# Context loads issued by ScalarE into six slots, three column maxima taken through TensorE instead of GpSimd, and every second tile of x of the first batch quantised by ScalarE

## The chip, the cores and the metric

One NeuronCore of one Trainium2 chip. The metric is the device time of one launch in microseconds (us), median of several runs; smaller is better. TensorE is called PE, VectorE DVE, ScalarE ACT, GpSimd POOL and SyncE SP, as the profile does.

## The reference

Two blocks over x of 2 x 1024 x 2048 float32, each with a residual:

```
q(v, s, z) = (clip(round(v / s + z), 0, 255) - z) * s
x = x + q(layernorm(x)) @ q(ctx_4096)                 # ctx_4096: 2 x 2048 x 2048
h = layernorm(x)
dots  = softmax(h @ centroids.T / 0.1)                # 64 centroids
hits  = dots > 0.01
query_sel, cluster_sel = any over clusters, any over rows
row_sel = cluster_sel[assignments]
x = x + where(query_sel[:, None] & row_sel[None, :], h @ weight.T + bias, 0)
```

The scales are 8/255 and the zero points 128, so quantised values are whole numbers from 0 to 255. Both batches together share cluster_sel.

## The kernel before

One Bass program with hand-written waits on semaphores, one instruction list per engine. Everything is held transposed (features on the partitions), 128 features to a tile, so y = x + attention has 16 tiles n of 128 x 1024 for each of the two batches.

**Batch 0, quantising.** Rows of x come in 16 tiles t of 128 x 2048 (`load_x`, four in flight in the free half of XY): 0 to 7 belong to batch 0, 8 to 15 to batch 1. For each tile DVE takes mean and variance (`stats`, `variance`), ACT the root (`root`), DVE the inverse (`inverse_root`) and then `to_u8` writes the 8-bit values into one of two buffers xu; PE turns the pairs of bytes over (`transposes`), ACT spreads them out as float16 (`place_q1T`), and for batch 1 ACT also sums the bytes of each row (`byte_sum`). `to_u8(t)` of batch 1 waits for the byte sum of tile t - 2, whose buffer it overwrites. The context comes as 16 tiles T per batch, each in two halves of 512 KB, into one staging buffer RC (`load_ctx`, issued by SP); ACT quantises them into one of four slots (`quant_ctx`). SP issues all loads in one fixed order, so a load that waits holds up those behind it.

**Batch 0, attention.** For the first four n the work is cut into quarters of two row tiles (`quarter`), interleaved with the transposes of the next pair. From n = 4 on, `attention(0, n)` is two groups of 16 matmuls of 512 columns; between them stand the transposes of the row tiles of batch 1. DVE adds the result to y (`add_group`), POOL sums y over n for the mean (`add_sum`).

**Batch 1, attention.** `attention(1, n)` runs while the layernorm of batch 0 goes on beside it. First half, n = 0 to 7: DVE subtracts the mean from two tiles of y per n (`centre`), ACT squares them (`square`), POOL sums the squares (`add_square`), DVE adds the attention and sums it (`add_sum`). Then PE sums the squares over the partitions (`variance`), and in the second half DVE and ACT scale the rows and split them into a high and a low float16 (`scale_rows`, `high`, `low`).

**Maxima.** The centroids and each of the 16 weight tiles o are split into float16 parts too, by a power of two taken from the largest magnitude. DVE takes the largest of each partition (`max_w`), POOL the largest over the partitions (`over_partitions`, a PARTITION_ALL_REDUCE), DVE the scale (`scale_chain`), ACT the high part (`high_w`), DVE the low part (`low_w`). Then PE can run `dense(o, g)`: 48 matmuls of 512 columns for each of four column groups.

**After attention.** The logits of batch 0 are taken (`logits0`), dense(0, 0), dense(0, 1), dense(1, 0) and dense(1, 1) run while the same mean and variance work is done for batch 1, now with the squares summed by POOL for ten tiles and by DVE for six. `variance(1)` stands in the middle of dense(1, 1). After the logits and the selection the rest is dense for o = 2 to 15, four groups each, with weights, masks and output stores beside it.

Names the text uses: `peaks`, the change's tile for a maximum; `wst`, the small tile with the maxima and scales; L numbers are lines of the kernel before. Two places that a sentence can't say:

```
            def over_partitions(o, s):
                wait(pool, wmax_ready, o + 1)
                pool.partition_all_reduce(wst[:, s, 1:2], wst[:, s, 0:1], P, bass.bass_isa.ReduceOp.max).then_inc(wall_ready, 1)
...
            pool.wait_ge(cmax_ready, 1)
            pool.partition_all_reduce(wst[:, 2, 1:2], wst[:, 2, 0:1], P, bass.bass_isa.ReduceOp.max).then_inc(call_ready, 1)
```

Of the kernel before, what the change touches and what calls it, by code (L numbers as in the profile page):

```python
# [39 lines left out]
def bass_xattn_ffn(nc, x, xT, ctx_t, params, w_t, cent_t, bias_t, assign_b, out_t):  # L40
# [15 lines left out]
    with ExitStack() as ctx:  # L56
# [3 lines left out]
        def sem(name):  # L60
# [93 lines left out]
        rdiag = TT[1].rearrange("p (t m) -> p t m", m=P)  # L154
        rs = sb("rs", [P, 5, MT], F32)
# [16 lines left out]
        def spot(t):  # L172
            return t % 3 if t < MT else 2 * (1 - t % 2)

        (x_in0, x_in1, c_in0, c_in1, par_in, xt_in0, xt_in1, misc_in, asg_in, cent_in, w_in0, w_in1, stats_in, stats_saved,
         stored0, stored1) = [sem(n) for n in (
            "x_in0 x_in1 c_in0 c_in1 par_in xt_in0 xt_in1 misc_in asg_in cent_in w_in0 w_in1 stats_in stats_saved "
            "stored0 stored1").split()]
        x_in, c_in, w_in, stored = [x_in0, x_in1], [c_in0, c_in1], [w_in0, w_in1], [stored0, stored1]
        xt_in = [xt_in0, xt_in1]  # L180
        consts, const_step, const_ready = [sem(n) for n in "consts const_step const_ready".split()]
        stat_step, var_ready, root_ready, rstd_step, inv_ready, u8_ready, xq_ready, tp_ready, q1_ready = [
            sem(n) for n in "stat_step var_ready root_ready rstd_step inv_ready u8_ready xq_ready tp_ready q1_ready".split()]
# [14 lines left out]
        waited = sem("waited")  # L198
        low_zero, sums_ready, byte_sums, shift_step, mcol_ready, true_ready = [
# [13 lines left out]
        qb_bank = [5, 5, 0, 1]  # L213

# [23 lines left out]

        def apart(eng, value):


            if not isinstance(value, int):
                eng.sem_inc(waited)
# [8 lines left out]
        def _(sp):  # L252
            def load_x(t, s):

                wait(sp, u8_ready, t - XR + 1)
                apart(sp, t)

                wait(sp, x_in[s], 8 * (t - s))
                apart(sp, t)
                sp.dma_start(xs(t), x[bass.ts(t, P), :].rearrange("p (h m) -> p h m", h=2)).then_inc(x_in[s], 16)  # L260

            def load_ctx(T):
                for h in range(2):

# [13 lines left out]
            for j in range(PEEL):  # L278
                load_x(2 * j, 0)
                load_x(2 * j + 1, 1)  # L280
                if j == 0:
                    load_ctx(0)
# [1185 lines left out]
```

## Time and profile before

| | us |
|---|---|
| runs of the kernel before | 1063.75, 1065.47, 1067.26 (median 1065.47) |
| the profiled execution, its own time | 1066.8 |
| span of its profile | 1064.8 |
| busy in the span: PE, DVE, ACT, POOL | 960.6, 623.2, 287.3, 184.7 |
| attention(0, 4), the first whole one, begins on PE | 73.4 |
| batch 1 begins on PE | 159.5 |
| sums of squares of batch 0 (`variance(0)`) begin on PE | 248.1 |
| sums of squares of batch 1 (`variance(1)`) begin on PE | 401.2 |
| dense for o = 2 begins on PE | 477.1 |

The profile is of one execution. The span runs from the first to the last instruction; the 2.0 us between it and the execution's own time lie outside it. Idle time of an engine counts only where others wait for it. "issue" in a row is time in which an engine waited for nothing that the profile shows.

### The profile page before, as it was taken

The page shows a single profiled execution, that of the slowest core. Times are in us where ns is not written, and L with a number is a line of the kernel's source. Part 1 is how long each engine was busy: PE and PEld are TensorE (multiplying, and loading weights), DVE is VectorE, ACT ScalarE, POOL GpSimd, SP SyncE. Part 2 cuts the span into 40 slices and gives each one's busy share as a digit, 9 for nine tenths or more (in the row PEclk, how much of TensorE's full clock was granted, in tenths as well). Part 3 has the DMA queues.
Part 4 walks back from the last instruction along what each step waited for, and adds up shares of the span by engine and source line. Part 5 has one row for each costly group of instructions (what it writes and reads, how often), then busy time and mean ns, then how long its engine had stood idle before and what let it go on. Part 6 is the DMA issues. An engine that isn't in the chain of part 4 may idle for free.

```text
span 1064.8 us, 14128 instructions
## 1 busy us (share of the span) xinstructions
PE 960.6 (90%) x5220; PEld 466.4 (44%) x5220; DVE 623.2 (59%) x928; ACT 287.3 (27%) x289; POOL 184.7 (17%) x106
## 2 busy tenths in 40 slices
PE   1889998698887558979999999999999999999998
PEld 1664443244354225634444444444444444444443
DVE  6976545395996499868854344355254353443433
ACT  3546673455433153422201101101011011011000
POOL 1024331563332276700000000000000000000000
PEclk9999998898998888989999999999999999999999
DMA  8959863564531000102301201111011021010000
GB/s 310 323 198 317 314 219 105 172 203 154 208 108 40 22 18 1 50 40 72 117 30 59 69 20 69 34 55 69 20 69 59 30 69 59 30 59 30 20 30 30
DMA packets 32500, 103.82 MB, mean 98 GB/s; under 512 B 5584, under 2 KB 5584, under 8 KB 30288
## 3 DMA queue, kind: packets, MB, share of 16 engines
q1 hardware_dynamic: 32336, 103.32, 27.6%
q8 instruction: 24, 0.39, 0.2%
q0 software_dynamic: 128, 0.02, 0.1%
q14 instruction: 12, 0.10, 0.1%
HBM read 86.53 MB, written 16.79 MB: 97 GB/s over the span
## 4 chain that ended last, share of the span: by engine, by line
PE 71%; DVE 11%; issue 9%; ACT 4%; POOL 3%; DMA 1%; DVEq 1%; SPq 0%; ACTq 0%; POOLq 0%
PE ps L1355 19%; PE ps L1356 19%; PE ps L1357 19%; PE ps L1186 14%; DVE XY L856 4%; POOL acc L433 3%; DVE RX L851 2%; ACT XY L493 2%; DVE XY L810 1%; DMA RC<-in_ctx_t 1%; DVE XY L777 1%; PE ps L1231 1%; ACT RX L525 1%; ACT RQ L503 1%; DVE RX L820 1%
## 5 line engine op out<-in xcount | busy, mean ns | idle before, releaser
L1355 PE MATMUL ps<-XY,R 128*128 128x512 f16 x1024 | 391.0, 382 | 22.6 <-DVE R L979 20.3
L1356 PE MATMUL ps<-XY,R 128*128 128x512 f16 x1024 | 390.8, 382 | 0.0
L1357 PE MATMUL ps<-XY,R 128*128 128x512 f16 x1024 | 390.4, 381 | 0.0
L1125 DVE TENSOR_TENSOR acc<-acc,RQ 128x512 f32<-128x512 f32 x63 | 43.4, 689 | 248.5 <-ACT acc L674 248.5
L674 ACT ACTIVATE acc<-ps,rsel,osc 128x512 f32<-128x512 f32 x63 | 48.6, 777 | 475.1 <-PE ps L1357 440.8
L1355 PEld LDWEIGHTS ps<-XY,R 128*128 128x128 f16 x1024 | 100.8, 98 | 144.0 <-DVE R L979 13.6
L1357 PEld LDWEIGHTS ps<-XY,R 128*128 128x128 f16 x1024 | 100.8, 98 | 122.6 <-issue 3.2
L1356 PEld LDWEIGHTS ps<-XY,R 128*128 128x128 f16 x1024 | 100.7, 98 | 119.6 <-issue 2.8
L1186 PE MATMUL ps<-R,RQ 128*128 128x512 f16 x512 | 118.4, 393 | 23.0 <-ACT RQ L503 15.1
L388 POOL PARTITION_ALL_REDUCE wst<-wst x16 | 8.5, 534 | 505.0 <-DVE wst L975 469.7
L1186 PEld LDWEIGHTS ps<-R,RQ 128*128 128x128 f16 x512 | 51.0, 101 | 89.9 <-issue 24.7
L1186 PE MATMUL ps<-XY,RQ 128*128 128x512 f16 (+1 forms) x320 | 62.2, 359 | 14.8 <-ACT XY L493 8.8
L777 DVE SCALAR_TENSOR_TENSOR XY<-ps,cst,XY 128x512 f32 (+1 forms) x64 | 46.1, 746 | 49.9 <-PE ps L1186 49.4
L433 POOL TENSOR_TENSOR acc<-acc,RX 128x1024 f32<-128x1024 f32 x24 | 65.8, 2742 | 50.3 <-issue 32.8
L503 ACT ACTIVATE RQ<-RC,par,cst 128x1024 uint8<-128x1024 f32 x48 | 57.6, 1233 | 18.3 <-DMA RC<-in_ctx_t 16.6
L1186 PE MATMUL ps<-XY,RX 128*128 128x512 f16 (+1 forms) x320 | 57.5, 336 | 0.0
L810 DVE TENSOR_TENSOR XY<-XY,RX 128x1024 f32<-128x1024 f32 (+1 forms) x32 | 53.3, 1712 | 0.0
L525 ACT ACTIVATE RX<-XY 128x1024 f32<-128x1024 f32 (+1 forms) x32 | 33.6, 1054 | 67.4 <-POOL acc L433 45.7
L1186 PEld LDWEIGHTS ps<-XY,RQ 128*128 128x128 f16 x320 | 33.3, 106 | 41.2 <-ACT XY L493 9.2
L856 DVE TENSOR_TENSOR XY<-RX,XY 128x1024 f32 (+1 forms) x28 | 49.7, 1774 | 0.2 <-ACT XY L530 0.2
L1128 DVE TENSOR_TENSOR RQ<-RQ,acc 128x512 f32<-128x512 f32 x63 | 43.6, 692 | 6.6
L1112 DVE SCALAR_TENSOR_TENSOR RQ<-RQ,RX 128x512 f32<-128x512 f32 x64 | 44.3, 692 | 2.2
(170 smaller groups left out, 845.6 us busy)
## 6 DMA issues: line engine op xcount, KB each, us to landing
RC<-in_ctx_t SPq DMA_DIRECT2D x64, 512.0 KB, 4.7
XY<-in_x SPq DMA_DIRECT2D x16, 1024.0 KB, 7.5
XY<-in_xT SPq DMA_DIRECT2D x32, 512.0 KB, 6.4
out_t<-RQ SPq DMA_DIRECT2D x64, 256.0 KB, 2.3
RC<-in_w_t SPq DMA_DIRECT2D x8, 1024.0 KB, 5.0
R<-in_w_t SPq DMA_DIRECT2D x8, 1024.0 KB, 5.2
RX<-row_stats SPq DMA_DIRECT2D x1, 2048.0 KB, 8.4
RX<-in_cent_t SPq DMA_DIRECT2D x1, 512.0 KB, 3.9
```

What stands on the lines that cost most here:

```text
L433: pool.tensor_tensor(acc0[:, :], acc0[:, :], TT[s], ALU.add).then_inc(accp_ready, 1)
L503: act.activation(q2_low[slot][:, KH * h:KH * (h + 1), :], ctx_f[h], ACT.Identity, scale=col(INV_S2), bias=par[:, 3:4]).then_inc(q2_ready, 1)
L525: act.activation(TT[s], XY[:, j, b * MB:(b + 1) * MB], ACT.Square).then_inc(sq_ready, 1)
L674: act.activation(t_out[g % 2], ps[banks[s][g]][:, :], ACT.Identity, scale=osc[:, s, :], bias=bcol(o)).then_inc(masked_ready, 1)
L777: dve.scalar_tensor_tensor(out=yv, in0=ps[bank][:, :], scalar=col(S12T), in1=yv, op0=ALU.mult, op1=ALU.add).then_inc(y_ready, 1)
L810: dve.tensor_tensor(v, v, MR, ALU.subtract).then_inc(xc_ready, 1)
L856: dve.tensor_tensor(XYh[:, j, (2 * b + 1) * MB:(2 * b + 2) * MB], XN[s], XYh[:, j, 2 * b * MB:(2 * b + 1) * MB], ALU.subtract).then_inc(lo ...
L1112: dve.scalar_tensor_tensor(out=u, in0=u, scalar=1.0 / XN_SCALE, in1=mean_std[:, 1, g * G:(g + 1) * G], op0=ALU.mult, op1=ALU.mult).then_in ...
L1186: last = pe.matmul(acc, qt[:, k, :], q1T(b, k)[:, m], start=(k == 0 and not frac), stop=(k == NK - 1))
L1355: pe.matmul(acc, w_hi[s][:, k, :], hi, start=(k == 0), stop=False)
L1356: pe.matmul(acc, w_hi[s][:, k, :], lo, start=False, stop=False)
L1357: return pe.matmul(acc, w_lo[s][:, k, :], hi, start=False, stop=(k == NK - 1))
```

## The change

- **Context loads.** `load_ctx` goes from SP to ACT: `quant_ctx(T)` quantises both halves of T and then issues both loads of T + 1. The slots become six: the two new ones lie in xq and in RX. SP keeps the loads of x (four semaphores, no order with the context any more), of xT and of the weights. POOL clears two more slots at the start.
- **Order in batch 0.** The quarters are reordered so that the transposes of a pair of tiles stand earlier; the value that picks the branch is read before the first transposes. The loops of batch 0 on PE, DVE, ACT and SP are written out, with the quantising of T two slots further ahead (`refill`) and before `byte_sum`.
- **Odd tiles.** `odd_u8`: the tiles t = 1, 3, 5, 7 are quantised by ACT, the even ones by DVE.
- **Maxima.** For the centroids and the weight tiles 0 and 1 POOL has no part any more: DVE spreads the partition maxima over a diagonal (`peak_diagonal`), PE adds them over the partitions into every row (`peak_rows`, one float32 matmul of 128 columns), DVE takes the largest and scales it (`peak_everywhere`). From o = 2 on POOL does it as before.

```
-        q2 = [q2_a[:, 0], q2_a[:, 1], q2_b[:, 0], q2_b[:, 1]]
+        slots = [RQ[:, 0:2 * D], RQ[:, 2 * D:4 * D], RX[:, 4 * D:6 * D], RX[:, 6 * D:8 * D], xq[:, :].bitcast(U8), RX[:, 2 * D:4 * D]]
+        q2 = [b.bitcast(F16).rearrange("p (k n) -> p k n", k=NK) for b in slots]
...
 sp:
+            for t in range(2 * PEEL):
+                load_x(t)
+                if t >= PEEL:
+                    load_xT(0, t - PEEL, t % 2)
...
+            for t in range(MT + 2, 2 * MT):
+                for p in range(2):
+                    n = 2 * (t - MT) + p
+                    load_xT(0, n, p)
+                load_x(t)
             wait(sp, tp_ready, 2 * MT)
             sp.dma_start(TT[0], cent_t.rearrange("p k c -> p (k c)")).then_inc(cent_in, 16)
...
 pool:
-            pool.wait_ge(cmax_ready, 1)
-            pool.partition_all_reduce(wst[:, 2, 1:2], wst[:, 2, 0:1], P, bass.bass_isa.ReduceOp.max).then_inc(call_ready, 1)
...
-            over_partitions(0, 0)
             save_mean(1)
             for j in pool_tiles:
-                if j == 4:
-                    over_partitions(1, 1)
                 add_square(1, j, j % 2, first=(j == 0))
...
 act:
+            def load_ctx(T):
+                for h in range(2):
+                    wait(act, q2_ready, 2 * T - 1 + h)
+                    apart(act, T)
+                    act.dma_start(ctx_f[h], ctx_all[T, h]).then_inc(c_in[h], 16)
+
+            def quant_ctx(T, slot, free, more=True):
...
+                if more:
+                    load_ctx(T + 1)
+
+            def odd_u8(t):
+                act.wait_ge(inv_ready, t + 1)
+                wait(act, tp_ready, t - 1)
+                act.activation(xu[1].rearrange("p (m e) -> p e m", e=2), xs(t), ACT.Identity,
+                               scale=vst[:, 6, 1:2], bias=vst[:, 8, 1:2]).then_inc(odd_u8_ready, 1)
...
             quant_ctx(0, 0, 0)
+            root(0, 0, 2)
+            odd_u8(1)
             for j in range(PEEL):
                 place_q1T(0, 2 * j, 2 * j, spot(2 * j))
                 place_q1T(0, 2 * j + 1, 2 * j + 1, spot(2 * j + 1))
+                root(2 * j + 2, 0, 2 if j < PEEL - 1 else 1)
+                quant_ctx(j + 1, j + 1, 0)
+                if j < PEEL - 1:
+                    odd_u8(2 * j + 3)
+            quant_ctx(PEEL + 1, PEEL + 1, 0)
             root(MT + 1, 1)
...
+            for i in range(1, MT):
+                if i < MT - 1:
+                    root(MT + i + 1, 1 - i % 2)
+                refill(2 * i + 4)
+                place_q1T(1, MT + i - 1, i - 1, spot(MT + i - 1))
+                refill(2 * i + 5)
+                byte_sum(MT + i - 1, i - 1, 1 - i % 2)
...
 dve:
+            def peak_diagonal(slot):
+                n = (slot + 1) % 3
+                dve.wait_ge(peak_step, 3 * n + 1)
+                dve.tensor_scalar(peaks, ident[:, :], wst[:, slot, 0:1], None, ALU.mult).then_inc(peak_ready, 1)
+
+            def peak_everywhere(slot):
+                n = (slot + 1) % 3
+                dve.wait_ge(peaks_out, n + 1)
+                dve.tensor_reduce(wst[:, slot, 1:2], ps[peak_bank[n]][:, P:2 * P], AX.X, ALU.max).then_inc(peak_step, 1)
+                dve.wait_ge(peak_step, 3 * n + 2)
+                dve.tensor_scalar(wst[:, slot, 1:2], wst[:, slot, 1:2], float(D), None, ALU.mult).then_inc(peak_step, 1)
...
 pe:
+            def peak_rows(n):
+                pe.wait_ge(peak_ready, n + 1)
+                pe.matmul(ps[peak_bank[n]][:, P:2 * P], onesN[:, :], peaks, start=True, stop=True).then_inc(peaks_out, 1)
...
-                attention(1, 0, 0, 0, frac, between=lambda: mean(0, 6, 0))
+                attention(1, 0, 0, 0, frac, between=lambda: (peak_rows(0), mean(0, 6, 0)))
...
-            logits0(mid=lambda: mean(1, 3, 0))
+            logits0(mid=lambda: (peak_rows(1), mean(1, 3, 0)))
             pe.wait_ge(wlo_ready, 1)
             pe.wait_ge(mu_ready, 2 * GB)
-            for g in range(GB):
-                dense(0, g)
+            dense(0, 0, mid={NK // 2: lambda: peak_rows(2)})
+            dense(0, 1)
```

On POOL, between the last sum of y of batch 0 and the first sums of squares, this stood before (acc is the running sum, L421 the maximum of the centroids, ISA an instruction that the list does not name):

```order
L421 ISA
L421 ISA wst<-wst 128x1 [waits cmax_ready]
L394 DMA row_stats<-true_mean 128x8x1 [waits true_ready]
L427 COPY acc<-RX 128x1024 [waits sq_ready]
L433 ISA
L433 TENSOR_TENSOR acc<-acc,RX 128x1024 [waits accp_ready,sq_ready] x3
```

The same place in the change:

```order
L388 REGISTER_ALU
L388 COMPARE_AND_BRANCH
L365 DMA row_stats<-true_mean 128x8x1 [waits true_ready]
L396 COPY acc<-RX 128x1024 [waits sq_ready]
L402 TENSOR_TENSOR acc<-acc,RX 128x1024 [waits accp_ready,sq_ready] x3
```

The maximum is gone, and with it the unnamed instruction ahead of it and the one ahead of the first sum of squares. The two maxima of weight tiles 0 and 1 stood in the same way, each with such a pair, and are gone likewise.

On ACT, one tile's step of batch 0 before (RC is the staging buffer, RX and RQ hold slots, R the placed tile, cu takes the byte sum's unused output); the loop is written for two steps:

```order
L482 ACTIVATE vst<-vst 128x1 [waits var_ready]
L493 ACTIVATE R<-ps,cst 128x8x128 [waits tp_ready]
L493 ACTIVATE R<-ps,cst 128x8x128
L512 ACTIVATE cu,usum<-xu 128x2048 [waits u8_ready]
L503 ACTIVATE RQ<-RC,par,cst 128x1024 [waits attn_ready,c_in0]
L503 ACTIVATE RQ<-RC,par,cst 128x1024 [waits c_in1]
```

This is the first step, the one of row tile 8; in the change it reads:

```order
L448 ACTIVATE vst<-vst 128x1 [waits var_ready] x2
L478 ACTIVATE RQ<-RC,par,cst 128x1024 [waits attn_ready,c_in0]
L478 ACTIVATE RQ<-RC,par,cst 128x1024 [waits c_in1]
L468 DMA RC<-in_ctx_t 128x1024 [waits q2_ready] x2
L459 ACTIVATE R<-ps,cst 128x8x128 [waits tp_ready]
L459 ACTIVATE R<-ps,cst 128x8x128
L478 ACTIVATE RQ<-RC,par,cst 128x1024 [waits attn_ready,c_in0]
L478 ACTIVATE RQ<-RC,par,cst 128x1024 [waits c_in1]
L468 DMA RC<-in_ctx_t 128x1024 [waits q2_ready] x2
L496 ACTIVATE cu,usum<-xu 128x2048 [waits u8_ready]
```

The byte sum of row tile 8 now stands behind two more context tiles and their loads (T = 6 and 7), and T = 4 and 5 stand ahead of this step; before, only T = 4 stood ahead of it.

## Rows read from the trace of the kernel before

**Rows 1.** Windows of 20 us: busy us per engine, PE clock, DMA share, GB/s.
```profile
180.00:200.00 20.00, 9.03 (x32) 3.55 (x32) 12.73 (x13) 5.06 (x6) 4.43 (x2) 0.76 0.30 79
560.00:580.00 20.00, 20.00 (x95) 9.04 (x93) 11.96 (x18) 3.56 (x3) 0.53 (x1) 1.00 0.22 79
```

**Rows 2.** What PE waited for, 0 to 480 us: total us, times, longest.
```profile
PE ps L1355 <- DVE R L979: 20.3, 3, 11.3
...
PE ps L1186 <- ACT RQ L503: 15.1, 2, 10.2
PE ps L1231 <- DVE RX L820: 13.1, 1, 13.1
```

**Rows 3.** Timeline of POOL, 150 to 500 us: start, us, what, [idle before].
```profile
171.97 0.38 POOL L421 PARTITION_ALL_REDUCE wst<-wst  x1 [8.89 <-issue]
176.65 1.20 POOL L394 DMA_DIRECT2D row_stats<-true_mean  x1 [4.30 <-DVE true_mean L797]
...
195.42 7.31 POOL L433 TENSOR_TENSOR acc<-acc,RX 128x1024 f32<-128x1024 f32 x3 [15.76 <-issue]
...
331.92 0.38 POOL L388 PARTITION_ALL_REDUCE wst<-wst  x1 [6.32 <-issue]
...
352.00 4.84 POOL L433 TENSOR_TENSOR acc<-acc,RX 128x1024 f32<-128x1024 f32 x2 [10.08 <-issue]
362.89 0.38 POOL L388 PARTITION_ALL_REDUCE wst<-wst  x1 [6.05 <-issue]
370.27 3.97 POOL L433 TENSOR_TENSOR acc<-acc,RX 128x1024 f32<-128x1024 f32 x1 [7.00 <-issue]
...
470.08 0.38 POOL L388 PARTITION_ALL_REDUCE wst<-wst  x1 [22.93 <-issue]
```

**Rows 4.** Timeline of DVE and ACT around the maximum of the centroids.
```profile
160.28 1.21 DVE L925 TENSOR_REDUCE wst<-RX 128x1 f32<-128x1024 f32 x1
...
173.20 1.15 ACT L589 ACTIVATE xq<-RX,wst 128x1024 f16<-128x1024 f32 x1 [10.78 <-DVE wst L927]
...
176.25 2.35 DVE L810 TENSOR_TENSOR XY<-XY,RX 128x1024 f32<-128x1024 f32 x2
```

**Rows 5.** Timeline of PE, the sums of squares of batch 0.
```profile
248.07 3.57 PE L1231 MATMUL ps<-onesN,acc 128*128 128x1 f32 x16 [2.57 <-POOL acc L433]
```

**Rows 6.** Groups by shape, DVE and POOL, 160 to 250 us: busy us, mean ns, idle before.
```profile
L810 DVE TENSOR_TENSOR XY<-XY,RX 128x1024 f32<-128x1024 f32 x4 | 4.7, 1218 | 0.0
...
L433 POOL TENSOR_TENSOR acc<-acc,RX 128x1024 f32<-128x1024 f32 x15 | 38.3, 2555 | 30.0 <-issue 15.8 <-ACT RX L525 12.7 <-POOL acc L433 1.2
```

**Rows 7.** Timeline of DVE and ACT from the maximum of weight tile 0 on.
```profile
323.32 2.28 DVE L975 TENSOR_REDUCE wst<-RC 128x1 f32<-128x2048 f32 x1
...
333.16 2.00 ACT L634 ACTIVATE R<-RC,wst 128x2048 f16<-128x2048 f32 x1 [12.25 <-DVE wst L971]
...
335.19 2.35 DVE L979 SCALAR_TENSOR_TENSOR R<-RC,wst,R 128x2048 f16<-128x2048 f32 x1 [2.07 <-ACT R L634]
...
363.30 0.15 DVE L913 TENSOR_SCALAR wst<-wst 128x1 f32<-128x1 f32 x1 [15.24 <-POOL wst L388]
...
404.87 0.17 DVE L828 TENSOR_SCALAR rs<-ps 128x8 f32<-128x8 f32 x1 [1.70 <-PE ps L1231]
```

**Rows 8.** The staging buffer RC, 0 to 160 us: issue times (ns), times to landing (us).
```profile
L266 SPq DMA_DIRECT2D RC<-in_ctx_t x36: 327/334/646, 2.6 to 151.0; - x36
...
DMA to landing us min/median/max: 3.4/4.8/8.8
```

**Rows 9.** Timeline of ACT and PE, 59 to 90 us.
```profile
59.62 4.13 ACT L493 ACTIVATE XY<-ps,cst 128x1024 f16<-128x1024 uint8 x4 [9.27 <-PE ps L1174]
...
73.41 7.07 PE L1186 MATMUL ps<-XY,RQ 128*128 128x512 f16 x32
...
77.59 2.37 ACT L503 ACTIVATE RQ<-RC,par,cst 128x1024 uint8<-128x1024 f32 x2
...
87.66 7.07 PE L1186 MATMUL ps<-XY,RX 128*128 128x512 f16 x32
```

More of the change, by code:

```diff
@@ L252, in _, with load_x @@
         def _(sp):
[L253 to L263, printed above, removed]
-                    wait(sp, q2_ready, 2 * T - 1 + h)
-                    sp.dma_start(ctx_f[h], ctx_all[T, h]).then_inc(c_in[h], 16)
-            ctx_all = ctx_t.rearrange("b n h p k m -> (b n) h p k m")
+            def load_x(t):
+                wait_u8(sp, t - XR)
+                wait(sp, x_in[t % XR], 16 * (t // XR))
+                sp.dma_start(xs(t), x[t * P:(t + 1) * P, :].rearrange("p (h m) -> p h m", h=2)).then_inc(x_in[t % XR], 16)
             xT_v = xT.rearrange("(n p) m -> n p m", p=P)
@@ L749, in inverse_root @@
                 dve.wait_ge(root_ready, t + tiles)
+                if isinstance(t, int) and t <= MT + 1:
+                    wait(dve, odd_u8_ready, min(t // 2, MT // 2))
                 dve.reciprocal(y, r).then_inc(rstd_step, tiles)
@@ L902, in _ @@
             add_group(0, 3, 1, 3, 1)
-            with dve.Fori(1, MT // 2 - 1) as j:
-                for s in range(2):
-                    step0(2 * j + s, s)
-            step0(MT - 2, 0)
-            step0(MT - 1, 1, last=True)
+            for i in range(2, MT):
+                step0(i, i % 2, last=(i == MT - 1))
+            def peak_diagonal(slot):
[8 more added lines that the diff above has]
+                dve.tensor_scalar(wst[:, slot, 1:2], wst[:, slot, 1:2], float(D), None, ALU.mult).then_inc(peak_step, 1)
+                dve.wait_ge(peak_step, 3 * n + 3)
             def scale_chain(slot, from_sem, count, step, base):
                 big, inv_e, sc, inv = [wst[:, slot, n:n + 1] for n in (1, 3, 4, 5)]
-                dve.wait_ge(from_sem, count)
+                if from_sem is not None:
+                    dve.wait_ge(from_sem, count)
                 dve.tensor_scalar(big, big, 2.0 ** -100, None, ALU.max).then_inc(step, 1)
@@ L1243, in batch0, with next_pair @@
             def batch0(frac):
+                def next_pair(r):
+                    for s in range(2):
+                        transposes(2 * r + s, s, spot(2 * r + s))
                 quarter(0, 0, frac)
@@ L1269, in batch0 @@
                 query_sums(3)
[L1271 to L1281 removed]
+                for i in range(2, MT):
+                    attention(0, 2 * i, 0, 2 * i % len(slots), frac)
+                    transposes(MT + i - 1, (i - 1) % 2, spot(MT + i - 1))
+                    attention(0, 2 * i + 1, 1, (2 * i + 1) % len(slots), frac,
+                              between=(lambda: transposes(2 * MT - 1, 1, spot(2 * MT - 1))) if i == MT - 1 else None)
             def batch1(frac):
                 pe.wait_ge(q1_ready, 4 * MT)
[L1286 removed]
+                attention(1, 0, 0, 0, frac, between=lambda: (peak_rows(0), mean(0, 6, 0)))
                 attention(1, 1, 1, 1, frac)
```

179 lines of the change are left out of this document (66 added, 113 removed).

## The prediction

> **What bounds the kernel now.** I read the windows first. From 485 us on PE is busy without a gap at full clock, as in the second window of [rows 1]: there nothing that the change touches can be won. The first window shows the other kind of stretch: PE 9 of 20 us busy, its clock at 0.76, every other engine part idle. So what can be won lies before 480 us, and I asked what PE waits for there [rows 2]: 20.3 us for the low part of a weight tile (L979), 15.1 us for quantised context (L503), 13.1 us for a sum of squares on DVE (L820). Those three engines wait in turn, and the timeline of POOL shows for what [rows 3]: before each PARTITION_ALL_REDUCE POOL stands still for 8.89, 6.32 and 6.05 us, and before the first add that follows one for 15.76, 10.08 and 7.00 us, each time on nothing that the profile shows. The order of the program has an unnamed instruction at each of these six places and the change has none of them. A maximum thus costs POOL 13 to 25 us, three times, where an add costs 2.4 (4.84 for two [rows 3]).
>
> **The change part by part.** I work against the profiled execution, 1066.8 us (span 1064.8); it lies 1.3 us above the median of the runs, 1065.5, which I take off at the end.
>
> *A. Batch 0, up to the start of batch 1.* From n = 6 PE runs without gaps, 14.25 us for each two n (87.66 - 73.41 [rows 9]), in the old kernel and in the new, so the term is when attention(0, 6) starts: 87.66 before. In the change it needs y of n = 4, which DVE adds after `to_u8(10)`, which waits for the byte sum of row tile 8, and that stands on ACT behind T = 4, 5, 6 and 7. ACT is the engine to count there. The last of the four placings of batch 0 starts at 59.62 and ends at 63.75 [rows 9]. In the change a pair costs ACT 4.1 for placing [rows 9], 2.4 for a context tile [rows 9], 2.0 for the odd tile (as the 128x2048 of L634 [rows 7]; nothing shows this form, it may be 1.4, as on DVE, or 2.4), 0.7 for two issues at SP's price of 0.33 [rows 8] and 0.2 for the root: 9.4, and I add 2.3 of waiting for transposes and statistics. The first pair is placed at about 24 (x tiles now share the start with the context, which takes back what the earlier loads of x give), the last at 24 + 3 x 11.7 = 59; whole attention starts near 68 instead of 73.4. That gain is then lost: T = 4 is done at 62, and T = 5, 6, 7 each need their load issued after the tile before (0.2), landed (L) and quantised (2.4), as RC is one buffer. With the byte sum, 2.8 with its issues, and 2.2 for the 8-bit tile and the add, attention(0, 6) starts at 62 + 3 x (2.6 + L) + 2.8 + 2.2 = 74.8 + 3 L. L was 3.4 at least, 4.8 in the median, 8.8 at most [rows 8]; with 4.8 it is 89.2, 1.5 late. A later step costs ACT 2 x (2.6 + L) = 14.8, about PE's 14.25; I allow 0.5 more. A = +2; with L = 3.4, -3; with 5.5 throughout, +8. An issue by ACT is not shown either; the dearest row, POOL's 1.20 [rows 3], would act like 1.7 us on L, and I take SP's because it is the same transfer. The two more slots to clear on POOL lie beside the first loads; the branch value read earlier, and the loops written out, I set at nothing beside ACT's chain.
>
> *B. The maximum of the centroids.* The partition maxima are there at 161.5 and ACT goes on at 173.20 [rows 4]. In the change DVE spreads them (0.2), PE takes its small matmul after the first group of attention(1, 0), at 163.1 anyway (0.4), then a reduction, a scaling and the chain of 0.15 us steps [rows 7]: 1.6. ACT goes on at 165.1, and the centring of y starts 3.05 later as before, at 168.2 instead of 176.25: -8, if byte sums are through by then (they end batch 0, so that is in A). The steps not shown, 128 columns from PSUM above all, may cost 0.2 or 0.7 each; that moves B by 1 at most.
>
> *C. The first half of batch 1.* From the start of centring to the sums of squares it took 248.07 [rows 5] - 176.25 = 71.8 us, 15.76 of it with POOL at a stand and ACT, then PE, behind it. Without the stand, which resource comes next? PE needs 8 x 7.07 = 57. DVE and POOL get slower together: a centring takes 1.22 alone and 1.75 on the mean of the others, an add on POOL 2.4 alone and 2.56 on the mean [rows 6], up to 3.1. I therefore sum the two as if one waited for the other: POOL 1 + 15 x 2.36 = 36.4, DVE 16 x 1.2 + 0.7 + 7 x 1.2 = 28.3, together 64.7. C = -7; if they overlap better, -10; if ACT's issues, 0.7 per tile, or the wait for loads that now follow both halves get between, -4.
>
> *D. The maxima of weight tiles 0 and 1.* The reduction of tile 0 ends at 325.60 [rows 7]; its result came at 332.30 [rows 3] and comes 1.6 us after in the change: -5.1 for the start of dense. DVE then stood 15.24 us for tile 1's [rows 7], POOL 10.08 and 7.00 [rows 3]. From 325.6 to the variance of batch 1 (404.87) it took 79.3. In the change centring starts at 6.8; POOL 1 + 9 x 2.36 = 22.3 and DVE 16 x 1.2 + 0.7 + 6 x 1.23 + 2.35 (L979) = 29.6, summed as above, make 52; 3 for hand-overs between ACT, POOL and DVE, 3.6 for the matmuls: 65.4. D, with the 5.1 in it, is -14; -11 if ACT's squares come late, -17 if some of DVE's work hides POOL's. What is late next is still that sum of squares: PE would reach it after 6.8 + 3 x 10.4 + 6 = 44 and wait. The small matmul for tile 1 stands in the middle of dense(0, 0), where PE comes about 10 us after its start and DVE has the maxima 8.5 after: no wait.
>
> *E. The maximum of weight tile 2* stays on POOL. It came 6.2 us after DVE's reduction (470.08; its 22.93 of idle holds the wait for DVE) [rows 3], in front of PE. In the change it is the first of its kind in the program, and the first before stood for 8.89 against 6.32 and 6.05: +2.7, or nothing.
>
> The Trainium skill (GPSIMD Engine Reference, section 2.1, Instruction dispatch) says that the first call to a freshly loaded kernel also pays about 6 us for loading its code, with no visible instruction. By that figure alone E would be nothing and the sum 2.7 us lower; the rows of 8.89 and 15.76 say that a load can cost more, and I go by them.
>
> Sum: 1066.8 + 2 - 8 - 7 - 14 + 2.7 = 1042.5, and 1.3 less for the median: **1041**.
>
> **The rivals.**
> 1. *Two queues take turns.* SP now issues 1 MB of x and two halves of xT in one go after each 8-bit tile, with no order against the context. If the two sides share the transfers' time, each context load that meets such a burst lands later: L of 6.3 instead of 4.8 for the three loads ahead of attention(0, 6), at 93.7, and two steps of 17.8 instead of 14.25 until x is all in: A = +13, 1052. For it: 36 context loads landed after anything from 3.4 to 8.8 us [rows 8], so load on the engines already tells. Against: the old order mixed the same bytes. The Trainium skill (DMA: Bandwidth & Descriptors, section Queues, rings and completion order) states the turn-taking: each DMA engine serves the queue rows it has work for in turn, packet by packet. That rule alone is this rival.
> 2. *The context chain becomes the bound: slower.* Every one of ACT's steps in batch 0 carries 2 L. The delay is 3 L - 12.9 ahead of n = 6 and 5 x (2 (2.6 + L) - 14.25) after it, 13 L - 58 in all; it eats the other terms, 26.6, from L = 6.5 on. At the largest landing, 8.8 [rows 8], or at 7.1 with POOL's price for issues, it is +56: 1095. For it: one staging buffer, loads issued only after both halves. Against: the median of 4.8 under load.
> 3. *The stands of POOL are not the maxima's.* If POOL stands before its first add in any case, C goes and D shrinks to its first 5: 1066.8 + 2 - 8 - 5 = 1055.8, 1055 for the median. For it: the rows call these gaps "issue". Against: all six stand at a maximum or right behind one.
> 4. *Loads come at 3.4 us, the start is quicker and E costs nothing*: A = -3, D = -17: 1030.
>
> **How the numbers follow.** Forecast 0.67 (1035 to 1048), rival 1 0.12, rival 2 0.05, rival 3 0.06, rival 4 0.10. A measurement of this kernel can tell about 0.3%, 3.2 us, from no change. All but rival 2 end more than that below 1065.5; the edge between them I give 0.02: faster 0.93, same 0.02, slower 0.05. For 8 in 10 the range reaches from rival 4 at 1030 to 1053: A = +8, C = -4, D = -11 and E = +2.7 make 1054.5, 1053 for the median, and rival 1 lies within.
>
> **What would show it.** Right: no stand of POOL over 1 us between 160 and 460 us; centring of batch 0 near 170; `variance(0)` near 235 and `variance(1)` some 25 us before 401, still behind a sum on DVE; the part from dense o = 2 on as long as before. On ACT in batch 0 context tiles 7 to 8 us apart, and PE waiting once, ahead of attention(0, 6), for DVE. Wrong: PE waiting for quantised context through n = 6 to 15 (rivals 1 and 2), or POOL standing before its first add (rival 3).

## The result, and the profile after

The changed kernel takes 1047.39 us (median of 4 runs, 1045.14 to 1050.72) against 1064.94 (4 runs): a ratio of 0.9835, 95% interval 0.9804 to 0.9867. It is faster by 17.6 us where 24.5 were forecast; the time lies in the range of 1030 to 1053. Its profiled execution took 1047.2 us, span 1045.1, 19.7 less than before.

| start of | before | after | difference | forecast |
|---|---|---|---|---|
| attention(0, 4) | 73.41 | 72.29 | -1.1 | -5.4 |
| attention(0, 6) | 87.66 | 96.82 | +9.2 | +1.5 |
| batch 1 | 159.47 | 170.36 | +10.9 | +2 |
| centring of batch 0 | 176.25 | 180.45 | +4.2 | -6 |
| variance(0) | 248.07 | 248.07 | 0 | -13 |
| variance(1) | 401.2 | 381.5 | -19.7 | -27 |
| end of the span | 1064.8 | 1045.1 | -19.7 | -24.3 |

The maxima gave what they promised, and batch 0 took a good part of it back. POOL's timeline of the changed kernel from 165 us on (start, us, what, idle before), to hold against [rows 3]:

```profile
180.84 1.20 POOL L365 DMA_DIRECT2D row_stats<-true_mean  x1 [6.94 <-DVE true_mean L779]
182.82 1.03 POOL L396 COPY acc<-RX 128x1024 f32<-128x1024 f32 x1 [0.78 <-ACT RX L509]
184.01 2.36 POOL L402 TENSOR_TENSOR acc<-acc,RX 128x1024 f32<-128x1024 f32 x1 [0.16 <-ACT RX L509]
...
336.82 5.17 POOL L402 TENSOR_TENSOR acc<-acc,RX 128x1024 f32<-128x1024 f32 x2 [1.23 <-ACT RX L509]
...
451.40 0.38 POOL L359 PARTITION_ALL_REDUCE wst<-wst  x1 [28.87 <-issue]
```

None of the sums of squares is preceded by a stand any more; POOL waits for ACT's squares, 6.0 us at most. The first PARTITION_ALL_REDUCE is that of weight tile 2. PE's timeline in batch 0 and at the start of batch 1, the counterpart of [rows 9]:

```profile
80.07 7.07 PE L1190 MATMUL ps<-XY,RX 128*128 128x512 f16 x32
96.82 8.75 PE L1190 MATMUL ps<-XY,RQ 128*128 128x512 f16 x32 [9.68 <-DVE XY L759]
...
170.36 2.96 PE L1190 MATMUL ps<-R,RQ 128*128 128x512 f16 x13
174.98 0.82 PE L1190 MATMUL ps<-R,RQ 128*128 128x512 f16 x3 [1.65 <-issue]
175.64 0.38 PE L1222 MATMUL ps<-xu,onesN 128*128 128x128 f32 x2
```

In the whole attentions of batch 0 PE waits once, ahead of attention(0, 6), for DVE's add of y (L759), and the 32 matmuls behind that wait take 8.75 us instead of 7.07. DVE waited for ACT; ACT's timeline of the same stretch says for what:

```profile
59.86 4.13 ACT L459 ACTIVATE XY<-ps,cst 128x1024 f16<-128x1024 uint8 x4 [2.54 <-PE ps L1178]
...
63.95 2.38 ACT L478 ACTIVATE xq<-RC,par,cst 128x1024 uint8<-128x1024 f32 x2
65.24 1.46 ACTq L468 DMA_DIRECT2D RC<-in_ctx_t  x2
72.18 1.24 ACT L478 ACTIVATE RX<-RC,par,cst 128x1024 uint8<-128x1024 f32 x1 [5.84 <-DMA RC<-in_ctx_t]
74.74 1.24 ACT L478 ACTIVATE RX<-RC,par,cst 128x1024 uint8<-128x1024 f32 x1 [1.31 <-DMA RC<-in_ctx_t]
...
80.73 2.48 ACT L478 ACTIVATE RQ<-RC,par,cst 128x1024 uint8<-128x1024 f32 x2 [4.04 <-DMA RC<-in_ctx_t]
...
89.65 2.47 ACT L478 ACTIVATE RQ<-RC,par,cst 128x1024 uint8<-128x1024 f32 x2 [3.90 <-DMA RC<-in_ctx_t]
90.92 1.56 ACTq L468 DMA_DIRECT2D RC<-in_ctx_t  x2
92.53 1.91 ACT L496 ACTIVATE cu<-xu 128x2048 uint8<-128x2048 uint8 x1 [0.41 <-ACT RQ L478]
```

T = 4 is done at 66.3, and T = 5, 6 and 7 follow one behind the other, each waiting for its own load, until 92.1; the byte sum of row tile 8 (L496), for which `to_u8(10)` and with it the adds of n = 4 wait, comes only then. The windows of PE's clock (us, busy us of PE, PEld, DVE, ACT, POOL, clock, DMA share, GB/s) show what the wait costs beyond itself: the granted clock, 1.00 in both windows of the kernel before, is 0.75 around it, a mix of the chip's two levels (2.4 and 1.2 GHz).

```profile
80.00:100.00 20.00, 10.25 (x40) 4.21 (x41) 10.78 (x23) 13.58 (x13) 7.01 (x3) 0.75 0.75 261
100.00:120.00 20.00, 20.00 (x104) 9.41 (x102) 11.72 (x31) 11.75 (x12) 7.12 (x4) 0.99 0.77 278
```

DVE's and ACT's timelines at weight tile 0, to hold against [rows 7]:

```profile
321.99 2.28 DVE L976 TENSOR_REDUCE wst<-RC 128x1 f32<-128x2048 f32 x1
324.31 0.29 DVE L891 TENSOR_SCALAR xu<-ident,wst 128x128 f32<-128x128 f16 x1
325.48 0.29 DVE L897 TENSOR_REDUCE wst<-ps 128x1 f32<-128x128 f32 x1 [0.89 <-PE ps L1222]
...
331.20 5.46 DVE L792 TENSOR_TENSOR XY<-XY,RX 128x1024 f32<-128x1024 f32 x4
```
```profile
326.82 2.00 ACT L615 ACTIVATE R<-RC,wst 128x2048 f16<-128x2048 f32 x1 [7.24 <-DVE wst L972]
```

ACT goes on 2.55 us after DVE's reduction has ended (324.27), where it took 7.56 before. What PE waits for, 0 to 480 us (total, times, longest), against [rows 2]:

```profile
PE ps L1178 <- DVE xu L750: 20.3, 1, 20.3
PE ps L1190 <- DVE XY L759: 17.6, 7, 9.7
PE ps L1190 <- ACT RQ L478: 10.5, 4, 5.1
PE ps L1240 <- DVE RX L802: 8.9, 1, 8.9
PE ps L1358 <- DVE R L983: 7.5, 1, 7.5
```

The waits for the low part of a weight tile (20.3 us in three) are down to one of 7.5, at o = 2. The sums of squares of the two batches on PE, which stood at 248.07 [rows 5] and 401.2:

```profile
248.07 1.95 PE L1240 MATMUL ps<-onesN,acc 128*128 128x1 f32 x16 [2.38 <-POOL acc L402]
...
381.48 3.57 PE L1240 MATMUL ps<-onesN,RX 128*128 128x1 f32 x16 [8.93 <-DVE RX L802]
```

### The profile page after: what moved, and what is told of

Its sections match the earlier page's. It is cut to its first block, busy times and chain, and to the rows that moved or that the text cites. A ratio compares the mean times of both kernels' runs of the same rounds, so it can differ in the third digit from the quotient of the medians.

```text
span 1045.1 us, 13796 instructions
## 1 busy us (share of the span) xinstructions
PE 956.0 (91%) x5226; PEld 464.7 (44%) x5226; DVE 627.5 (60%) x933; ACT 297.5 (28%) x293; POOL 181.3 (17%) x105
## 4 chain that ended last, share of the span: by engine, by line
PE 69%; DVE 16%; DMA 5%; issue 4%; ACT 3%; DVEq 1%; POOL 1%; ACTq 0%; SPq 0%; POOLq 0%
PE ps L1358 19%; PE ps L1359 19%; PE ps L1360 19%; PE ps L1190 11%; DMA RC<-in_ctx_t 5%; DVE XY L838 4%; DVE XY L792 3%; DVE RX L833 2%; ACT RQ L478 1%; ACT XY L459 1%; DVE RX L802 1%; DVE bnst L715 1%; DVE XY L759 1%; DMA XY<-in_x 1%; DVE R L983 1%
## 5 line engine op out<-in xcount | busy, mean ns | idle before, releaser
L1129 DVE TENSOR_TENSOR acc<-acc,RQ 128x512 f32<-128x512 f32 x63 | 43.4, 689 | 246.4 <-ACT acc L655 246.4
L1358 PEld LDWEIGHTS ps<-XY,R 128*128 128x128 f16 x1024 | 100.7, 98 | 129.6 <-issue 11.4
L1190 PE MATMUL ps<-R,RQ 128*128 128x512 f16 x512 | 116.2, 387 | 14.9 <-DVE XY L759 7.9
L759 DVE SCALAR_TENSOR_TENSOR XY<-ps,cst,XY 128x512 f32<-128x512 f32 (+1 forms) x64 | 45.8, 745 | 37.0 <-PE ps L1190 36.8
L1190 PE MATMUL ps<-XY,RQ 128*128 128x256 f16 (+1 forms) x256 | 48.5, 355 | 20.9 <-DVE XY L759 9.7
L478 ACT ACTIVATE RQ<-RC,par,cst 128x1024 uint8<-128x1024 f32 x44 | 53.0, 1235 | 30.7 <-DMA RC<-in_ctx_t 24.5
L384 POOL TENSOR_TENSOR acc<-acc,XY 128x1024 f32<-128x1024 f32 x15 | 35.3, 2354 | 67.2 <-DVE XY L759 66.4
L1119 DVE TENSOR_TENSOR RQ<-RQ,RX 128x512 f32<-128x512 f32 x64 | 44.3, 692 | 2.2
```

Source lines behind the costliest of these rows:

```text
L478: act.activation(q2_low[slot][:, KH * h:KH * (h + 1), :], ctx_f[h], ACT.Identity, scale=col(INV_S2), bias=par[:, 3:4]).then_inc(q2_ready, 1)
L759: dve.scalar_tensor_tensor(out=yv, in0=ps[bank][:, :], scalar=col(S12T), in1=yv, op0=ALU.mult, op1=ALU.add).then_inc(y_ready, 1)
L1119: dve.tensor_tensor(u, u, mean_std[:, 0, g * G:(g + 1) * G], ALU.add).then_inc(y_step, 1)
L1190: last = pe.matmul(acc, qt[:, k, :], q1T(b, k)[:, m], start=(k == 0 and not frac), stop=(k == NK - 1))
L1358: pe.matmul(acc, w_hi[s][:, k, :], hi, start=(k == 0), stop=False)
```

## The experiments

Theory: all of the gain is the maxima's, worth some 29 us; batch 0 in its new form costs 11, because the byte sum stands behind two context tiles whose loads land late. The rivals: the new start gains something too; the context chain is late whatever stands behind it; and, for the stages, the ones named in each expectation. Each row shows the median of 4 or 5 runs, and the ratio to the kernel before as run beside it.

| kernel | us | ratio, 95% interval |
|---|---|---|
| the change | 1047.39 | 0.9835 (0.9804 to 0.9867) |
| e1 maxima alone | 1036.38 | 0.9706 (0.9690 to 0.9722) |
| e2 new start alone | 1078.40 | 1.0093 (1.0074 to 1.0111) |
| e3 change, byte sums first | 1041.16 | 0.9740 (0.9716 to 0.9764) |
| e4 change, loads of x held | 1047.29 | 0.9814 (0.9778 to 0.9850) |
| e5 change, xT of batch 1 held | 1051.43 | 0.9867 (0.9821 to 0.9912) |
| e6 change, POOL called beforehand | 1041.87 | 0.9775 (0.9731 to 0.9819) |
| e7 change, odd tiles by DVE | 1049.38 | 0.9857 (0.9811 to 0.9904) |
| e9 change, clearing apart | 1051.41 | 0.9866 (0.9828 to 0.9903) |
| e10 change, mean written later | 1046.35 | 0.9806 (0.9788 to 0.9824) |
| e11 maxima alone, tile 2 early | 1026.64 | 0.9609 (0.9590 to 0.9628) |
| e12 change, e3 and tile 2 early | 1028.49 | 0.9633 (0.9611 to 0.9656) |
| e13 e12 and e10 | 1029.44 | 0.9624 (0.9599 to 0.9649) |

**The two halves of the change (e1, e2).** In e1 the kernel before gets `peak_diagonal`, `peak_rows` and `peak_everywhere` and loses the three calls on POOL; in e2 the change loses the former and gets the latter back:

```
 pool:                                   # e2; e1 is the reverse, on the kernel before
+            pool.wait_ge(cmax_ready, 1)
+            pool.partition_all_reduce(wst[:, 2, 1:2], wst[:, 2, 0:1], P, bass.bass_isa.ReduceOp.max).then_inc(call_ready, 1)
             save_mean(0)
...
+            over_partitions(0, 0)
             save_mean(1)
             for j in pool_tiles:
+                if j == 4:
+                    over_partitions(1, 1)
```

> The kernel before with the maxima part of the change alone (centroids, weight tiles 0 and 1 through DVE and PE; batch 0, its loads and its four slots as before). Theory 1, the whole gain comes from the three maxima (terms B, C, D) and the part at the start only costs: batch 1 begins at 159.5 as before, centring near 169.5, variance(0) near 236 to 241, variance(1) 25 to 31 us earlier than 401; time 1034 to 1040, so faster than the whole change (1047.4). Rival, a good part of the gain comes from the new start: 1055 or more. In either case dense for o = 2 waits 7 to 10 us for POOL's first maximum.

> The change with the three maxima back on POOL as before (loads by ACT, six slots, odd tiles and the order of batch 0 as in the change). Theory 1: batch 1 begins at 170.4 as in the change, 10.9 us late, and POOL's stands come after that, so slower than before: 1070 to 1077. Rival (the start is worth nothing or a gain once POOL stands again, since its stand hides the late start): 1060 to 1066.

Both came out as the theory said, e2 1.4 us beyond its range. The maxima alone are 31 us faster than the kernel before and 11 faster than the whole change; the start alone costs 11. In e1 centring comes 8.7 us after batch 1 (16.8 before), variance(0) 65.1 after that (71.8), variance(1) 135.0 after that (153.1). In e2 POOL stands again, at the same places:

```profile
184.73 0.38 POOL L411 PARTITION_ALL_REDUCE wst<-wst  x1 [7.86 <-issue]
...
210.68 4.83 POOL L402 TENSOR_TENSOR acc<-acc,RX 128x1024 f32<-128x1024 f32 x2 [18.25 <-issue]
```

**Why batch 0 is late (e3, e4).** e3 moves one line, e4 holds SP's loads of x back:

```
 act:                                    # e3
             for i in range(1, MT):
                 if i < MT - 1:
                     root(MT + i + 1, 1 - i % 2)
+                byte_sum(MT + i - 1, i - 1, 1 - i % 2)
                 refill(2 * i + 4)
                 place_q1T(1, MT + i - 1, i - 1, spot(MT + i - 1))
                 refill(2 * i + 5)
-                byte_sum(MT + i - 1, i - 1, 1 - i % 2)
 sp:                                     # e4
             for t in range(MT + 2, 2 * MT):
+                if t >= MT + 4:
+                    sp.wait_ge(q2_ready, 2 * (2 * t - 17))
                 for p in range(2):
```

> The change with the byte sum of each row tile ahead of the two context tiles of its step on ACT. Theory 1, the 9.7 us ahead of attention(0, 6) are the byte sum of row tile 8 standing behind T = 6 and 7: attention(0, 6) begins at 87 to 89 instead of 96.8, the clock stays full there, time 1036 to 1039. Rival, the context chain (load, quantise, next load through one buffer) is the bound whatever the order: PE waits the same time for quantised context of n = 6 or 7, time 1044 to 1047.

> The change with SP's loads of row tiles 12 to 15, and the xT tiles ahead of each, held back until context tiles 7, 9, 11, 13 are begun, so that they no longer share the DMA engines with T = 5, 6 and 7. Theory 1, the landings of 6.0 to 8.3 us for those three come from sharing: they fall to 5 or less, attention(0, 6) begins near 91 instead of 96.8, time 1040 to 1043. Rival, they land late because ACT issues them or as one tile follows another through one buffer: landings stay at 6 to 8 and the time at 1046 to 1048.

In e3 attention(0, 6) starts at 89.94 after a wait of 0.70 instead of 9.68, though the byte sum's three context tiles land as late as in the change; the time, 1041.2, is 2 us beyond the range. In the profiled execution attention(0, 4) itself started 2.1 later, batch 1 begins 7.5 us earlier than in the change (162.9), and 4.2 of that is left at variance(1): at the start of batch 1 PE stops for 3.0 us (1.7 in the change) and then waits 3.5 for a context (2.1). So the order was the cause, and late loads became a delay through it. In e4 the landings did fall, and the time did not. Landings (us, least, median, most) of the context loads issued from 64 to 91 us, of the change and of e4, then PE's timeline of e4:

```profile
DMA to landing us min/median/max: 3.3/6.9/8.3
```
```profile
DMA to landing us min/median/max: 3.4/4.9/7.9
```
```profile
93.85 8.68 PE L1192 MATMUL ps<-XY,RQ 128*128 128x512 f16 x32 [6.42 <-DVE XY L761]
...
125.11 7.07 PE L1192 MATMUL ps<-XY,xq 128*128 128x512 f16 x32 [0.97 <-DVE XY L761]
...
141.74 1.46 PE L1192 MATMUL ps<-XY,RQ 128*128 128x512 f16 x6 [2.21 <-DVE XY L761]
```

The wait ahead of attention(0, 6) is 3.3 us shorter, and 3.2 come back at n = 10 and 12. There the add of y stands behind a `to_u8` that waits 6.8 and 7.9 us for ACT's byte sum, as ahead of n = 6, and ACT stands for one half of the context tile in front of that byte sum:

```profile
119.11 1.24 ACT L480 ACTIVATE RX<-RC,par,cst 128x1024 uint8<-128x1024 f32 x1 [4.59 <-DMA RC<-in_ctx_t]
...
135.74 1.24 ACT L480 ACTIVATE RQ<-RC,par,cst 128x1024 uint8<-128x1024 f32 x1 [5.62 <-DMA RC<-in_ctx_t]
```

The loads of these tiles were issued within 2 us of SP's held loads of xT and x (from 110.9 and 126.5 on), and the slower half landed after 8.2 and 9.3 us. So sharing with SP's loads is what makes context loads late (rival 1's mechanism; of the 11 us that rival 1 adds to A, 3 x 1.2 came, those ahead of attention(0, 6)), and to hold SP's loads back only moves the place.

**The odd tiles (e7) and the clearing (e9).** In e7 DVE writes both 8-bit tiles of a pair (the values, the buffer and the semaphore of `odd_u8`). In e9 POOL clears slots 0 to 3 first and slots 4 and 5 after the first 8-bit tile:

```
 pool:                                   # e9
             pool.memset(ident[:, :], 0.0).then_inc(consts, 1)
+            for region in slots[:4]:
+                pool.memset(region.bitcast(F32), 0.0).then_inc(low_zero, 1)
             pool.wait_ge(consts, 1)
...
-            for region in slots:
-                pool.memset(region.bitcast(F32), 0.0).then_inc(low_zero, 1)
...
+            pool.wait_ge(u8_ready, 1)
+            for region in slots[4:]:
+                pool.memset(region.bitcast(F32), 0.0).then_inc(low_zero, 1)
```

> The change with the four odd tiles of batch 0 quantised by DVE again, behind the even tile of the pair; ACT does none. Theory 1, ACT waits for PE's transposes ahead of each placing (2.5 to 3.6 us), so that what it does between placings is worth little: attention(0, 4) within 1.5 us of 72.3, time 1045 to 1049. Rival, ACT's chain bounds the quarters: the three later pairs each come 2.1 us earlier, attention(0, 4) near 66 to 68, time 1041 to 1043; or DVE bounds them, and the time is over 1050.

> The change with POOL clearing slots 0 to 3 ahead of its first other work and slots 4 and 5 only after the first 8-bit tile. Theory 1, DVE's small step of 2.7 us at 14.4 (0.8 before) is held by POOL's clearing, which the two more slots and POOL's later start lengthen: the step takes under 0.5 us, the first transposes start near 18 instead of 20.3, attention(0, 4) 2 to 3 us earlier, time 1044 to 1045.5. Rival, the step waits for something else (its input, the loads), or the start is regained by attention(0, 6) behind the context chain: 1046 to 1048.

e7 can't be told from the change by its time: the odd tiles matter little on either engine. (Its attention(0, 4) begins at 74.8; in the profiles of kernels whose start is that of the change it lies between 72.3 and 74.4, so a shift of 2 us there says little.) e9 is 4 us slower (3 by the ratios, whose intervals overlap), against both expectations, and yet shows the thing it was made for. DVE and POOL of the change at the start, then the same places of e9:

```profile
14.41 2.71 DVE L723 TENSOR_SCALAR vst<-mv 128x2 f32<-128x2 f32 x1
```
```profile
11.00 0.28 POOL L344 TENSOR_SCALAR_AFFINE_SELECT ident<-ident 128x128 f16<-128x128 f16 x1 [10.06 <-issue]
...
13.47 1.84 POOL L351 MEMSET RX<- 128x1024 f32 x2
15.26 0.94 POOL L351 MEMSET xq<- 128x1024 f32 x1
16.16 0.94 POOL L351 MEMSET RX<- 128x1024 f32 x1
```
```profile
14.16 0.17 DVE L726 TENSOR_SCALAR vst<-mv 128x2 f32<-128x2 f32 x1
20.55 0.17 DVE L735 RECIPROCAL vst<-vst 128x2 f32<-128x2 f32 x1 [6.22 <-ACT vst L451]
```
```profile
16.49 0.28 POOL L346 TENSOR_SCALAR_AFFINE_SELECT ident<-ident 128x128 f16<-128x128 f16 x1 [12.00 <-issue]
```

A step of 128 x 2 elements takes 2.71 us and ends at 17.12, when POOL's last clearing does (17.10); without the clearing beside it, it takes 0.17. But POOL stands 10 to 12 us before its first operation that isn't a clearing; what e9 put ahead of it moved the end of that stand and the constants behind it from 11.0 to 16.5. ACT's first operation waits for those, its first context tile follows at 17.4, and the first root only behind that, at 20.2 instead of 17.2.

**The first half of batch 1 (e5, e10).** From centring to variance(0) it took 67.6 us in the change and 65.1 in e1. e5 holds xT of batch 1 back; e10 moves POOL's write of the mean, whose 4 KB go to memory in single words:

```
 sp:                                     # e5
             for n in range(NT // 2):
+                if n >= 2:
+                    sp.wait_ge(q2_ready, 2 * (NT + n + 1))
                 load_xT(1, n, n % 2)
 pool:                                   # e10
-            save_mean(0)
             squares0(0)
...
+            save_mean(0)
+            for j in range(NT - 4, NT):
+                add_square(0, j, j % 2)
             save_std(0)
```

> The change with xT of batch 1, tiles 2 to 7, each held back until the context tile of its own n is quantised. Theory 1, the first half of batch 1 fell short (68.6 us from centring to variance(0) against 64.7 worked out) because the context loads share with sixteen xT loads that SP issues in one run: the landing of 11 us at 185 us falls to 5 or less, PE's three waits there (5.4 us) go, variance(0) 3 to 5 us earlier, time 1042 to 1044.5. Rival, DVE and POOL bound that half and the landings are hidden: variance(0) within 1.5 us, time 1046 to 1048.

> The change with POOL's write of the mean of batch 0 (row_stats, 1024 single words, 4 KB) moved from ahead of the sixteen sums of squares to behind the twelfth. Theory 1, this write is what makes the loads issued within some 8 us of it land after 10 to 11 us (kernel before: 9.5; the maxima alone: 9.4): the loads at 185 us land after 6 or less, those issued near the write's new place (about 225 to 235 us) after 9 or more; centring to variance(0) 65 to 66 us instead of 67.6, if nothing is lost where it now stands. Rival, the run of xT loads by SP or ACT's issue makes them late: landings of 10 to 11 stay at 185 us, and those near 230 stay at 4. The time itself moves by at most 3 us either way.

In e5 the expectation failed: the loads at 187 us still land after 10.0 to 11.4. The half is shorter all the same, 65.4 us, but that gain is lost again behind it: the held xT tiles meet POOL's next write of single words at 254, ACT waits there 4.7 us for half a context tile, and the time is 1051.4. e10 moves the late landings as the theory said, if not quite to its numbers (6 or less, 9 or more): landings of the context loads issued from 184 to 199 us, in the change and in e10, and in e10 of those issued from 230 to 240, where the write stands now (230.0; the change 3.7 to 4.3 there):

```profile
DMA to landing us min/median/max: 6.5/9.7/11.2
```
```profile
DMA to landing us min/median/max: 4.6/6.4/8.2
```
```profile
DMA to landing us min/median/max: 8.4/8.5/8.5
```

The half takes 65.3 us (181.1 to 246.4). The median is 1 us lower, which the measurement can't tell from nothing. So the write makes loads late; that it is what makes the half long is not shown. In e7, where the write stands at its old place and the loads behind it land after 10.4 to 10.5 us, the half takes 64.3, and in e1, where one pair lands after 9.4 to 9.5, 65.1.

**The maximum of weight tile 2 (e6, e11 to e13).** e6 makes one more call on POOL, whose result nobody uses, where POOL has nothing else to do; e11 and e12 move DVE's part of the real one forward instead:

```
 pool:                                   # e6
+            pool.partition_all_reduce(wst[:, 2, 1:2], wst[:, 2, 0:1], P, bass.bass_isa.ReduceOp.max).then_inc(member_step, 1)
             with pool.Fori(1, OT // 2) as j:
 dve:                                    # e11 on e1, e12 on e3
+            max_w(2, 0)
             shift_logits(1)
...
-            max_w(2, 0)
             scale_w(2, 0)
```

> The change with one more PARTITION_ALL_REDUCE on POOL, of old values and with its result unused, behind its last other work at 423 us, so that the first one that is waited for is the second. Theory 1, the 6.3 us between DVE's largest of weight tile 2 and POOL's maximum are POOL's own preparation at the first call after other work, whoever calls: the maximum comes within 1 us of DVE's, dense for o = 2 waits 0.5 to 2 us instead of 7.5, time 1040 to 1042. Rival, the wait is the reduction itself or its hand-over: dense waits 6 to 7.5 us as before, 1046 to 1048.

> The kernel before with the maxima part alone, as in the first experiment, and DVE's largest of weight tile 2 moved from behind the selection to ahead of the last logits, so that POOL's preparation lies beside the selection. Theory 1, the start's rewriting is worth less than nothing and POOL's first call is what dense for o = 2 waits for: wait at o = 2 under 2 us instead of 7.3, time 1029 to 1032, the fastest of all. Rival, POOL's preparation comes when it is called at last or the wait passes to ACT's or DVE's part of the weight tile: 1035 to 1037.

> The change with the byte sums ahead of the context tiles on ACT and DVE's largest of weight tile 2 moved ahead of the last logits. Theory 1, the two add up: 1041.2 less 5.5 to 7 us, 1034 to 1036, still 4 to 6 us behind the kernel before with the maxima alone and the same move. Rival, the new start mended is as good as the old: within 2 us of that kernel.

> The mended change (byte sums first, largest of weight tile 2 early) with POOL's write of the mean of batch 0 behind the twelfth sum of squares as well. Theory 1, what that write held up was 1 to 2 us of the first half of batch 1, and it stays won when the start is earlier: 1025.5 to 1028, at least level with the best so far (1026.6). Rival, the gain is taken back by the loads that now meet the write at its new place: 1028 to 1030.

POOL's timeline of e6, and what PE then waits for in its dense part:

```profile
436.59 0.38 POOL L438 PARTITION_ALL_REDUCE wst<-wst  x1 [5.92 <-issue]
447.66 0.35 POOL L359 PARTITION_ALL_REDUCE wst<-wst  x1 [10.69 <-DVE wst L977]
```
```profile
PE ps L1359 <- DVE R L984: 1.4, 1, 1.4
```

DVE's reduction ahead of the real call, in the change and in e6:

```profile
442.83 2.28 DVE L976 TENSOR_REDUCE wst<-RC 128x1 f32<-128x2048 f32 x1
```
```profile
445.17 2.27 DVE L977 TENSOR_REDUCE wst<-RC 128x1 f32<-128x2048 f32 x1
```

The unused call has the stand, and the real one begins 0.2 us after DVE's reduction has ended (it was 6.3) and has its answer 0.4 later. In e11 and e12 PE has no wait left after 400 us; that is worth more than the wait's 7.3 us (1036.4 to 1026.6 in e11), because PE comes out of the wait at half its speed as well: in e1 as in the change its first nine matmuls at o = 2 stand 0.43 us apart, the others 0.22, which makes 1.9 us more. e11 is the fastest kernel of the study, 40 us below the one before. The theory's second part fell: e12, the change with two things mended, lies within 2 us of e11, intervals overlapping, and begins batch 1 at 161.0 (e1 at 161.5, e11 at 162.5). The new start mended is as good as the old one, no better. e13 adds e10 and gains nothing.

## Why the prediction was right, and where its terms were off

Direction, mechanism and range held: the stands of POOL were the maxima's (rival 3 is out, [rows 3] against POOL's rows above; in e2 the stands are back), and the one place at which PE was to wait in the whole attentions of batch 0 is the one where it waits. The point lay 6 us too low. By its own terms, in the profiled executions:

- **A, +2 forecast, +10.9 measured.** Two terms failed. The first is the quarters: T = 4 was to be done at 62 and was done at 66.3. The first transposes begin at 20.3 us, where they began at 16.5 before (the start was set at nothing; POOL's longer stand and its clearing are in it), so that the first pair is placed by 25.5 and not by about 24; and a pair took 12.8 us, not 11.7, as ACT waits 2.5 to 3.6 us for PE's transposes ahead of each placing, besides up to 2.3 for statistics and its own issues. The prediction doesn't say whether its 59 is the start or the end of the last placing; 62 and 68 follow only if it is the end, which came at 64.0. The second is the value of L: 4.8 was the median of the kernel before [rows 8]; the three that counted took 8.6 us a tile with quantising, an L of 6.0, and e4 shows that SP's loads beside them are the reason. Together 4.3 + 3 x 1.2 = 7.9, against the 7.6 by which attention(0, 6) missed its 89.2. The rest, 1.7, is the group at lower clock behind the wait, which no term had. After that the steps kept PE's pace, as forecast, and rival 2's longer delay never came. e3 shows that the order of ACT's work was the lever.
- **B, -8 forecast, -6.7 measured.** In e1 it is the 8.7 us that the sum gives, to the tenth. In the change PE stops for 1.65 us in the first group of batch 1, on nothing that the profile shows (174.98), and reaches its small matmul 5.3 us after batch 1 began, not 3.5 as in e1; the diagonal was ready at 3.6 (3.4 in e1). The maxima are not what stops PE. All eleven kernels with the new start have a stop of 0.9 to 3.0 us there, and e2 has it without any small matmul:

```profile
178.74 0.39 PE L1185 MATMUL ps<-R,RQ 128*128 128x512 f16 x1 [1.97 <-issue]
```

  So it is part of the price of the new start, whose written-out loops the prediction set at nothing; what PE waits for is open.
- **C, -7 forecast, -4.2 measured.** Summing DVE and POOL as if one waited for the other gave 64.7; e1 has 65.1 and e10 65.3. The allowance "the wait for loads that now follow both halves" (-4) is what happened: PE waits there 5.3 us for quantised context, three times. Why the loads are late is shown only in part (POOL's write of single words, which was not on the list), and what makes the half 2.5 us longer than in e1 stays open.
- **D, -14 forecast, -18.4 measured**, 5.0 of it ahead of dense as put (5.1). From centring to variance(1) it took 50.3 us, not 52 + 3: here DVE and POOL overlap more than in C. Another 1.3 was won between C and D, which no term had: the sixteen matmuls of variance(0) ran at full clock (1.95 us, against 3.57 [rows 5]), while the group behind them took 5.30 us, against 5.00 before.
- **E, +2.7 forecast, 0.1 measured.** POOL's maximum of tile 2 begins 6.3 us after DVE's reduction has ended, as before (6.2), though it was now the first of its kind. The longer first stand of 8.89 [rows 3] was the wrong row. The Trainium skill (GPSIMD Engine Reference, section 2.1, Instruction dispatch) gives about 6 us for the first call to a freshly loaded kernel: by that E was nothing, and the trace agrees (6.3; 5.92 for the call of e6).

10.9 - 6.7 - 4.2 - 1.3 - 18.4 = -19.7, the difference of the spans (from variance(1) to the end both kernels take 663.6 us). Against the forecast A, B and C lost 8.9 + 1.3 + 2.8 = 13.0 us, and D, the clock at variance(0) and E gave back 4.4 + 1.3 + 2.7 = 8.4. That a forecast with two failed terms came within 6 us is in part luck. Three slips of the working don't touch this: rival 2's "26.6" is 8 + 7 + 14 - 2.7 = 26.3; by rival 2's own 13 L - 58 an L of 5.5 throughout gives +13.5, not the +8 that the upper end of the range takes; and the sign "no stand of POOL over 1 us between 160 and 460 us" left out the maximum of weight tile 2, whose stand E itself counts and which lies ahead of 451.40.

## What to carry to other kernels

When a chain of load, work, next load runs through one buffer, look at what stands behind it on the same engine: a small step that another engine waits for belongs ahead of the chain, whose landings are longer than their median just when both queues are full. A maximum over partitions on POOL costs a stand at the call (some 6 us here) and another at the next ordinary add; give it to engines that do other work there already, or make the call where nobody waits. And test the parts of a change apart: here one part was worth 31 us and the other cost 11.

## What the runs showed of the hardware

- POOL stands before its first ordinary add after a PARTITION_ALL_REDUCE even longer than before the call itself: 15.76 and 18.25 us in batch 1 (before and e2), 10.08 and 7.00 later. Why these differ was not tried.
- At the start POOL stood 7.93 us in the kernel before and 10.06 to 12.00 in the kernels whose first loads go through two queues. That the fuller queues lengthen it was not tried by itself.
- A write of 1024 single words by POOL takes 9 to 12 us to land, and 512 KB loads issued 4 to 6 us after the write of the mean land after 8.4 to 13.4 instead of some 4; e10 moved this together with the write.
- POOL's clearing holds a step of DVE on 128 x 2 elements until its end (2.71 us against 0.17). The Trainium skill (SBUF — State Buffer, section SBUF: two separate sides) says that for some of DVE's operations the two engines share a pair of ports under a lock which blocks the other for the whole instruction. The trace agrees and goes further: the step was held over the rest of a row of clearings, not one.
- ACT issues a load in 0.33 us, as SP does. The two of a tile lie 1.5 us from start to end, since the second waits for the half that it overwrites; ACT quantises that half meanwhile and is left idle for 0.4 to 0.5 us (the prediction put 0.7).
